# Rearranging the one-hot steps, the warming products and the last load and store of a graph-attention and feed-forward kernel

**Trace summary.** The page is one execution under the profiler, slowest core; times in us unless marked ns, Lnnn a source line. Parts: engine busy times, 40 slices in busy tenths (PEclk is TensorE's granted clock), DMA queues, the critical chain, the costliest instruction groups (busy, mean ns, idle before and its releaser), DMA issues.

```text
span 55.1 us, 1131 instructions; the slowest of 8 cores (53.6 to 55.1 us)
## 1 busy us (share of the span) xinstructions
PE 47.8 (87%) x410; PEld 37.9 (69%) x410; DVE 37.9 (69%) x101; ACT 32.8 (60%) x65; POOL 11.5 (21%) x30
## 2 busy tenths in 40 slices
PE   2999998999999995999883999999999999379450
PEld 2999875958584682985563998898888765056430
DVE  0701989359029639919964488999999999879740
ACT  0901853040269876520790499999999999940450
POOL 4300019995000000040024997000000000000000
DMA  0399999999999999998999999999999999992803
GB/s 0 76 351 167 221 333 307 333 170 76 88 94 88 68 83 94 88 88 62 91 88 86 94 92 92 92 74 82 81 90 84 90 79 72 81 91 15 284 4 95
DMA packets 3319, 6.40 MB, mean 116 GB/s; under 512 B 497, under 2 KB 1777, under 8 KB 3186
## 3 DMA queue, kind: packets, MB, share of 16 engines
q0 software_dynamic: 2160, 3.15, 71.5%
q1 hardware_dynamic: 1152, 3.18, 19.7%
q10 hardware_dynamic: 2, 0.00, 0.1%
HBM read 15.24 MB, written 0.52 MB: 286 GB/s over the span
## 4 chain that ended last, share of the span: by engine, by line
DMA 42%; PE 25%; DVE 15%; POOL 7%; ACT 5%; issue 2%; DVEq 0%; ACTq 0%
DMA f_w_linear<-wl 34%; DMA s_x_t<-x 8%; PE f_bank L322 7%; POOL f_w_linear L242 4%; PE f_bank L314 3%; PE f_bank L307 3%; PE f_bank L281 3%; PE f_bank L266 3%; ACT f_square L470 3%; DVE f_top L507 2%; DVE f_x_less L546 2%; DVE f_x L549 2%; DVE f_bn L554 2%; DVE f_xq L563 2%; POOL f_rms L253 2%
## 5 line engine op out<-in xcount | busy, mean ns | idle before, releaser
L350 PE MATMUL f_bank<-f_x_T,f_w_gating 128*128 128x256 fp8e4 (+1 forms) x160 | 14.4, 251 | 0.0
L350 PEld LDWEIGHTS f_bank<-f_x_T,f_w_gating 128*128 128x128 fp8e4 x160 | 13.0, 98 | 1.3
L380 PE MATMUL f_bank<-f_w_linear,f_acts 128*128 128x384 fp8e4 (+1 forms) x64 | 7.5, 273 | 2.0 <-DMA f_w_linear<-wl 2.0
L261 PE MATMUL f_bank<-f_idle 128*128 128x128 bf16 x84 | 7.7, 271 | 1.0 <-DVE f_idle L499 1.0
L380 PEld LDWEIGHTS f_bank<-f_w_linear,f_acts 128*128 128x128 fp8e4 x64 | 4.8, 98 | 4.6 <-DMA f_w_linear<-wl 2.8
L261 PEld LDWEIGHTS f_bank<-f_idle 128*128 128x128 bf16 x84 | 7.2, 127 | 1.0 <-DVE f_idle L499 1.0
L322 PE MATMUL f_bank<-s_W,f_h_T 128*128 128x256 f32 x32 | 7.7, 390 | 0.0
L322 PEld LDWEIGHTS f_bank<-s_W,f_h_T 128*128 128x128 f32 x32 | 5.6, 189 | 1.6 <-DVE f_h_T L539 0.5
L242 POOL DMA_DIRECT2D f_w_gating<-wg x8 | 4.4, 589 | 6.2 <-DMA s_x_t<-x 6.2
L496 DVE SCALAR_TENSOR_TENSOR f_seen<-f_w_gating,f_seen 128x512 uint32<-128x512 uint32 x8 | 5.5, 684 | 0.0
L460 ACT ACTIVATE f_gelu<-f_gate 128x512 bf16<-128x512 bf16 x8 | 5.0, 631 | 0.3
(11 more groups left out here) (94 smaller groups left out, 61.3 us busy)
## 6 DMA issues: line engine op xcount, KB each, us to landing
f_w_gating<-wg POOLq DMA_DIRECT2D x8, 256.0 KB, 17.6
s_x_t<-x SPq DMA_DIRECT2D x2, 512.0 KB, 5.6
s_W<-W SPq DMA_DIRECT2D x1, 1024.0 KB, 9.9
f_w_linear<-wl POOLq DMA_DIRECT2D x4, 192.0 KB, 15.2
s_first<-first SPq DMA_DIRECT2D x1, 546.0 KB, 8.3
out<-f_e SPq DMA_DIRECT2D x2, 192.0 KB, 2.3
f_w_linear<-wl POOLq DMA_DIRECT2D x1, 128.0 KB, 17.2
out<-f_e SPq DMA_DIRECT2D x2, 64.0 KB, 1.7
```

The lines of the kernel that those rows point to most:

```text
L261: pe.matmul(free_bank[:, 0:P], idle[:, :], idle[:, :], start=True, stop=True)
L350: mm = pe.matmul(dst[j % 2][:, i * OWN + r0:i * OWN + r1], w[:, g, k, i * P:(i + 1) * P], x_T[:, k, r0:r1], start=(k == 0), stop=(k == KD ...
L380: mm = pe.matmul(y_ps[c * OT + t], acts8[:, k, t * P:(t + 1) * P], w8_linear[c][:, k, :], start=(k == 0), stop=(k == HB - 1))
```

**Timings so far.**

| what | value |
| --- | --- |
| time, median of 3 runs | 57.29 us (57.24 to 58.68) |
| the profiled execution's own time | 56.51 us |
| its span on the slowest core (core 5) | 55.1 us (all cores: 53.6 to 55.1) |
| granted TensorE clock, mean per core | 0.990 to 1.000 |
| busy: PE, PEld, DVE, ACT, POOL | 47.8, 37.9, 37.9, 32.8, 11.5 us |
| POOL's queue: bytes written, share of 16 engines | 3.15 MB, 71.5% |
| last product (L380): PE busy, idle before it | 7.5 us; 2.0 us, for f_w_linear |
| warming products (L261): PE busy | 7.7 us, 84 products |

**Reference program.**

```python
def reference(x, ctx, W0, a_self0, a_neigh0, b0, W1, a_self1, a_neigh1, b1, w_gating, w_linear):
    # two graph-attention layers on ctx; the "adjacency" is layernorm(x):
    #   e = leaky_relu(self_i + neigh_j) + (-1e10) * (1 - adj);  alpha = softmax(e)
    #   out = elu(alpha @ (h @ W) + b)
    x = x + gat_two_layers(ctx, layernorm(x), W0, ..., W1, ...)
    # x: (4, 512, 512), ctx: (4, 512, 128), 8 heads of 64
    y = layernorm(x)
    # fp8 operands, w_gating (2, 512, 2048), w_linear (2048, 512)
    return x + qdot(gelu(qdot(y, w_gating[0])) * qdot(y, w_gating[1]), w_linear)
```

**Change tried.** The warming products become 512 columns wide (14 and 3 of them instead of 56 and 10, on another bank), those between the one-hot products go, and two openings of sums move ahead of the search's first result. Each tile's marks follow its search. The copy of the second turned tile is made in two halves, and the first two one-hot products wait only for the first. The six-block piece of `w_linear` is divided into four and two, so three late pieces have their squares summed on ScalarE instead of two. The last two additions become one over two neighbouring banks, and their stores one.

```diff
-WL_PARTS = [..., (0, 8, 1), (8, 6, 1), (14, 2, 1)]
+WL_PARTS = [..., (0, 8, 1), (8, 4, 1), (12, 2, 1), (14, 2, 1)]
-        idle = sb("idle", [P, P], BF16)
+        idle = sb("idle", [P, 512], BF16)
-        LATE = 2
+        LATE = 3
-        y_ps = [bank[i][:, 0:c1 - c0] for i, (_, c0, c1) in zip((1, 2, 7, 0), Y_PARTS)]
+        y_ps = [bank[i][:, 0:c1 - c0] for i, (_, c0, c1) in zip((7, 0, 1, 2), Y_PARTS)]
 # SyncE
-            for i, (t, c0, c1) in enumerate(Y_PARTS):
-                sp.wait_ge(out_ready, i + 1)
+            for t in range(OT):
+                c0, c1 = COLUMNS[0]
+                sp.wait_ge(out_ready, t + 1)
                 sp.dma_start(T["out"][t * P:(t + 1) * P, c0:c1], out_t[:, t, c0:c1]).then_inc(stored, 16)
+            c0, c1 = COLUMNS[1]
+            sp.wait_ge(out_ready, OT + 1)
+            sp.dma_start(T["out"].rearrange("(t p) d -> p t d", p=P)[:, :, c0:c1], out_t[:, :, c0:c1]).then_inc(stored, 16)
 # TensorE
-                    pe.matmul(free_bank[:, 0:P], idle[:, :], idle[:, :], start=True, stop=True)
+                    pe.matmul(free_bank[:, :], idle[:, 0:P], idle[:, :], start=True, stop=True)
-                pe.wait_ge(onehot_T_ready, OT)
+                pe.wait_ge(onehot_T_ready, OT if m < NT // 2 else OT + 1)
-            WARM_BETWEEN = [0, 12, 6, 0]
-            keep_warm(56, bank[2])
+            keep_warm(14, bank[3])
+            pe.wait_ge(consts_set, 7)
+            pe.wait_ge(b1_loaded, 16)
+            open_sums(0)
+            open_sums(1)
             turn(0)
-            keep_warm(10, bank[2])
+            keep_warm(3, bank[3])
             turn(1)
-            pe.wait_ge(consts_set, 7)
-            pe.wait_ge(b1_loaded, 16)
-            open_sums(0)
             for m in range(NT):
                 compose(m)
-                keep_warm(WARM_BETWEEN[m], bank[2])
-            open_sums(1)
 # ScalarE
-            for t in range(OT):
-                act.wait_ge(onehot_turned, t + 1)
-                A.copy(onehot_T[:, :, t * P:(t + 1) * P], ...)
+            copy_turned(0, 0, NT)
+            copy_turned(1, 0, NT // 2)
+            copy_turned(1, NT // 2, NT)
 # VectorE
-            for t in range(OT):
+            for t in range(NT):
                 find_tops(t)
                 mark_tops(t)
-            for t in range(OT, NT):
-                find_tops(t)
-            for t in range(OT, NT):
-                mark_tops(t)
-            add_rows(2)
-            add_rows(3)
+            dve.wait_ge(y_ready, 2 * OT)
+            V.tensor_tensor(out_t[:, :, c0:c1], pair[:, :, 0:c1 - c0], x1[:, :, c0:c1], ALU.add).then_inc(out_ready, 1)
```

More of the change, by code:

```diff
@@ L30 @@
 COLUMNS = [(0, 384), (384, D)]
-WL_PARTS = [(0, 4, 0), (4, 4, 0), (8, 4, 0), (12, 4, 0), (0, 8, 1), (8, 6, 1), (14, 2, 1)]
+WL_PARTS = [(0, 4, 0), (4, 4, 0), (8, 4, 0), (12, 4, 0), (0, 8, 1), (8, 4, 1), (12, 2, 1), (14, 2, 1)]
 XT = 2
@@ L47 @@
 BIG_BYTES = 0x40404040
-FAST_STORES = 4
+FAST_STORES = 3
 SQUARES_MAX = 0.99 * FP8_MAX ** 2
@@ L124, in fast_program @@
         ok_min = sb("ok_min", [P, 1])
-        bank = [st.enter_context(nc.psum_tensor(f"f_bank{i}", [P, 512], F32)) for i in range(8)]
+        pair = st.enter_context(nc.psum_tensor("f_pair", [P, 2, 512], F32))
+        bank = [pair[:, i - 1, :] if i in (1, 2) else st.enter_context(nc.psum_tensor(f"f_bank{i}", [P, 512], F32)) for i in range(8)]
         onehot_ps = [bank[0], bank[7]]
@@ L403, in scalar_program, with copy_turned @@
             square_x(1)
-            for t in range(OT):
+            def copy_turned(t, m0, m1):
                 act.wait_ge(onehot_turned, t + 1)
-                A.copy(onehot_T[:, :, t * P:(t + 1) * P],
-                       onehot_ps[t][:, :].bitcast(BF16)[:, 0:N].rearrange("p (m c) -> p m c", m=NT)).then_inc(onehot_T_ready, 1)
+                A.copy(onehot_T[:, m0:m1, t * P:(t + 1) * P],
+                       onehot_ps[t][:, :].bitcast(BF16)[:, m0 * P:m1 * P].rearrange("p (m c) -> p m c", m=m1 - m0)).then_inc(onehot_T_ready, 1)
+            copy_turned(0, 0, NT)
+            copy_turned(1, 0, NT // 2)
+            copy_turned(1, NT // 2, NT)
             for i in range(0, NT, 2):
```

**Estimate beforehand.** It took one stream of weight loads on POOL's queue as the bound. Core 5's 0.4 to 0.7 us and core 2's up to about 1 us together gave 0.6 below 57.29: 56.7 us, 8 in 10 between 56.1 and 57.4.

**Outcome.** The edit cost 1.4% of the run time.

The changed kernel takes 57.53 us (median of 12 runs) where the kernel before, run beside it on the same chip, takes 57.14 us. The ratio is 1.0144, with a 95% interval of 1.0102 to 1.0186: slower by 1.4%, about 0.8 us. Some executions of either kernel fall in a second, longer state, and they are in the medians but in no ratio, which is why the two medians lie only 0.4 us apart.

What follows compares the result with a forecast made beforehand.

Steps and rivals of the forecast that it cites:

- The span's end 1.3 us: End of the kernel on core 5: the span ends 1.3 us after the last store's issue, which ends at 53.80 us.
- the store and not the flag: End of the kernel: three squares on ScalarE instead of two, about 0.65 us each, do not matter, as the store ends the span.
- the division of the six-block piece brings 0.5 us: Last product, core 5: first four blocks land about 0.9 us earlier, at most eight products remain behind the last landing, 0.5 us less.
- the 0.1 us put down for its additional packets: Weight loads: the divided piece's additional packets cost perhaps 0.1 us, an estimate.
- VectorE's own chain of checks and additions: Core 2's end: late piece there at 50.49 us, but VectorE, behind with its checks, began the additions at 52.60.
- one addition and one store cost and bring about nothing: Last additions: one addition of 128x256 takes about what two narrow ones did, which was 0.49 us.
- the front gets 1.6 us shorter: Front of TensorE's work: less warming, one opening of sums moved ahead and later marks take away some 1.6 us.
- core 5 gains nothing by it: Core 5: the shorter front shortens nothing, as TensorE already waits 2.0 us for the same loads in the last product.
- The clock as the strongest way to a loss: Gate and up products: gaps near 9 us lower TensorE's clock, about 58.6 us; slower by over 2% had 0.07.
- The 58.6 us: Whole kernel's time if the granted clock falls and the 1.6 us won at the front are lost twice over.

**Why the prediction was wrong.**

**The outcome.** Forecast were 56.7 us, a gain of 0.6; measured were 57.53 us, a loss of 1.4% (0.8 us) beside the kernel before, outside the 56.1 to 57.4 us that the forecast gave. The main cause is the place of TensorE's third fetch of instructions. The wide and the omitted warming products take 134 recorded instructions (67 products with their weight loads) from TensorE, so that a fetch of 16,384 bytes, which had started at about 49 us, starts at 51.5 to 53.9 us, just ahead of TensorE's last branch and close to the issue of the last store. The branch then takes 0.64 to 1.77 us instead of 0.38 to 0.48, and the store lands later. The numbers that show it: the changed kernel with its 14 wide products at the start written as 56 narrow ones, all else as changed, takes 0.9968 (0.9924 to 1.0012) of the kernel before, and the kernel before with nothing but its narrow warming products written as wide ones takes 1.0352 (1.0291 to 1.0414) of it. The loss goes with the place of the fetch: at 48.7 us on a core of the first kernel, whose branch took 0.39 us, and at 53.1 us on a core of the second, whose branch took 1.96 us, both cores at full clock. The long branch marks the late fetch, but is not always what costs the time: it ended the span of the changed kernel, while on that core of the kernel slower by 3.5% it was done 1.0 us ahead of the end, which the last store's landing set (two small stores that landed in 3.0 us instead of 1.7). With the warming put back whole and every other part of the change kept, the ratio was 1.0018 (0.9968 to 1.0069), so no other part of the change is the cause.

**"The span's end 1.3 us" behind the store's issue.** This term of the sum was taken over from the kernel before, and is the step that failed: it measured 2.2 us on core 4, the slowest. There the store of 128 KB landed in 2.3 us and the span ended 0.3 us behind it, with TensorE's branch; with the fetch out of the way the same store landed in 1.8 to 2.0 us and the span ended 0.07 us behind it, 1.5 us behind the store's issue. The late landing and the late branch together are 0.7 us on core 4, and 0.5 us on average over the eight cores, of the 0.8 lost. The single store itself made the term 0.2 us longer, for which one issue less paid. The forecast also had it that the store and not the flag, on which the engines branch, ends the span. In the changed kernel the branch ended it on all eight cores, though not for a late flag: the branch started 1.4 us ahead of the store's landing on core 4, and took 1.77 us.

**That the division of the six-block piece brings 0.5 us.** This was the second step that failed, and it took the gain. Done alone, the ratio was 0.999 (0.9924 to 1.0056), an interval too wide to show the 0.1 us put down for its additional packets. The products behind the last landing did get fewer, and core 5's last addition came 3.47 us behind TensorE's restart on the fourth piece of `w_linear` instead of 4.19. But 3.5 us is VectorE's own chain of checks and additions from that piece, which the sum had put on core 2 alone. It set the last addition on the three slowest cores of the changed kernel, 4, 5 and 7 (0.2 us behind the last product); on the other five the addition followed the last product within 0.04 to 0.16 us. On average over the eight cores the last addition starts at 52.1 us in both traces.

**That one addition and one store cost and bring about nothing.** Right where the fetch is out of the way: done alone in the kernel before, 0.999 (0.9931 to 1.0049). With the fetch late it brings much: the changed kernel with two additions and two stores again took 1.0325 (1.0246 to 1.0404) of the kernel before, against 1.0144.

**That the front gets 1.6 us shorter and core 5 gains nothing by it.** The size was right where x lands late: from the first search to the second layer's first product, cores 1, 3 and 5 of the changed kernel take 10.6 us, against 12.1 to 12.2 on cores 1, 2, 5 and 7 before. Where x lands early, as on core 4, the warming is in the way:

```profile
1.20 5.58 PE f_bank L266 x14
6.78 1.06 PE f_pair L271 x4
7.83 0.33 PE f_bank L278 x4
```

That is the chain of waits of core 4 after: the first turn's input was there at 6.0 us, the turn starts at 7.8. The second half was right too: with nothing between the one-hot steps and the fetch out of the way, the ratio was 0.9968 (0.9924 to 1.0012), so that no gain is clear of the noise.

**The clock as the strongest way to a loss.** It did not come in the changed kernel: the granted clock is 1.00 in every window of core 4. It was a fair warning all the same. With six warming products fewer the granted clock was one half from about 7.4 to 14.3 us on core 0, and with 64 waits behind the first 14 products, after 2.04 us of an idle TensorE, from about 8.4 to 15.2 us; that kernel took 1.0267 of the kernel before. The 58.6 us named for this way don't come out of its own terms: 1.6 us lost beyond 57.29 are 58.9.

**What a fetch costs.** The trace shows fetches of 16,384 bytes a packet, and behind one that started late the branch took up to 1.4 us longer. The Trainium skill, "Runtime: NRT & Kernel Launch", section "Instruction fetch mechanics", has each engine's instructions fetched in blocks of 16 KiB over a DMA queue of its own, and warns that a taken branch whose target is outside the fetched window must wait for it. The trace agrees with the block's size; whether this branch waits for such a block no run here shows. By the same section the cost of a block boundary is mostly hidden: with the fetch at 49 us it was, but with the fetch right ahead of the branch it was not, and there the measurement decides.

**What stays open.** Why the branch has to wait about 2.4 us from the packet's start when the packet itself takes 0.9 to 1.4; why a fetch in flight also spreads the store's parts and lengthens the issue of a second small store (0.81 to 1.7 us for two); why one core of the changed kernel, with the fetch 0.37 us ahead of the store's issue, had its store land in 1.83 us all the same; and at which instruction the fetch is set off. That the packets are TensorE's is inferred from what moves them. Another queue of the kind "instruction", q14, has three packets near the end as well; it moved with the branch, its first starting 0.97 to 1.41 us behind the branch's start before and 0.97 to 1.05 after, so it is no likely cause, but no run took it away.

**What to carry to other kernels.**

When a change adds or takes many instructions on an engine that ends in a branch, look in the trace for that engine's instruction packets and for the branch's own duration in the view by source line, before and after: here a fetch that started less than some 2 us ahead of the branch undid the change, and 84 cheap recorded instructions more, elsewhere in the program, moved it out of the way. Fewer instructions for the same work is not by itself a gain. And a tail carried over from the trace before as a constant ("the end comes 1.3 us later") is a term like any other: ask what sets it.

**What the runs showed of the hardware.**

- TensorE's last branch took 0.38 to 0.50 us whenever the third 16,384-byte fetch had started 2.2 us or more ahead of it, and otherwise (1.8 us ahead or less) ended 2.4 to 3.3 us behind the fetch's start.
- With the fetch started less than 2 us ahead of the branch, two stores of 64 KB landed in 2.1 to 3.2 us (core by core, median of the two; 1.6 to 1.8 without), one of 128 KB in 1.8 to 2.4 in the changed kernel and to 2.6 with six warming products fewer (1.8 to 2.0 without). The division into two stores that is free elsewhere costs twice there, 1.0325 and 1.0352 against 1.0144. On one core of the kernel with wide products alone the fetch started only 1.4 us behind the issue of the last store, and its two stores landed in 1.6 us.
- An idle TensorE of 2.04 us at 6.2 us was followed by the lower clock level (granted clock 0.50, 1.2 instead of 2.4 GHz) until 15.2 us.
- A wait instruction on a semaphore long set is 51 ns in the trace, yet 64 of them in a row started about 106 ns apart and kept TensorE's sequencer from 1.3 to 8.0 us, twice that each.
